# Attention outputs kept with heads on the rows: sums by quarter arrays, small transfers and one reciprocal per branch

### Which function is being tuned?

```python
a1 = _attn(q, k1, v1, causal=True)
a2 = _attn(q, ks, vs, causal=False)      # 32 selected tokens
a3 = _attn(q, kw, vw, causal=True)
g = gate[:, :, None, None, None]
out = g[:, 0] * a1 + g[:, 1] * a2 + g[:, 2] * a3
out = out.transpose(0, 2, 1, 3).reshape(B, T, N_HEAD * V_HEAD)
return out @ w_proj
```

### What was edited?

The values of branches one and three lose their column of ones. Each product with values takes four heads, each with 32 columns of values in a quarter of the array, and then the same with 32 columns of ones, so that the sums stand on 32 equal rows for each head. ScalarE copies values and sums into `o1` or `o3`; the sums fall in one of two slots. For each group of heads a transfer takes one row of sums per head into `den` (16 rows in all). VectorE inverts `den` once a branch (`B_r1`, `B_r3`), four transfers spread every row over 32 rows of `rb`, and VectorE multiplies output, gate and inverse in one operation over 1024 columns. The selected branch is normalised ahead of its product (`B_n2`), and its product comes out with heads on the rows too. `B_out` reads the sum directly; the steps `B_o1:n`, `B_o3:n` and `B_oT` on TensorE and the additions on GpSimd go. `ORDER` is a new one.

```diff
@@ -65,27 +64,27 @@
 ORDER = steps("""
-    B_v:0 B_krope A_norm B_q:0 F1_norm A_xT A_qkv:0 A_split:0 B_qT:0 F1_xT B_gate B_krT B_q:1 B_rank B_kn:0
-    F1_h:0 A_turn:0 B_q:2 B_qT:1 B_q:3 B_max1:0 A_turn:1 A_qkv:1 A_split:1 B_max1:1 A_turn:2 F1_h:1 A_turn:3
-    B_qT:2 F1_h:2 B_max1:2 A_turn:4 B_qT:3 B_pos B_q:4 B_max1:3 B_q:5 A_turn:5 B_q:6 A_turn:6 B_max1:4 A_turn:7
-    B_w:0 A_max:0 A_max:1 B_qT:4 B_max1:5 A_max:2 A_max:3 A_max:4 B_qT:5 A_max:5 A_max:6 A_max:7 B_q:7 A_max:8
-    B_wT:0 A_max:9 B_kn:1 A_max:10 B_qT:6 A_max:11 A_m B_v:1 B_w:1 B_soft A_t:0 B_max1:6 A_t:1 A_t:2 B_qT:7
-    B_max1:7 B_sel B_max1:8 B_max1:9 B_keep A_t:3 B_max1:10 A_t:4 B_max1:11 A_t:5 B_w:2 B_ks B_m1 A_pv:0 B_w:3
-    B_w:4 B_ksT B_t1:0 B_wT:1 F1_out A_t:6 B_t1:1 B_t1:2 B_w:5 A_t:7 B_pv1:0 A_t:8 A_t:9 B_max3:0 B_o1:0 A_t:10
-    A_t:11 B_wT:2 B_max3:1 B_t1:3 A_pv:1 B_w:6 B_wT:3 B_vw:0 B_t1:4 A_o B_max3:2 B_max3:3 B_t1:5 B_wT:4 B_max3:4
-    A_yT B_t1:6 B_pv1:1 A_out B_t1:7 B_t1:8 B_wT:5 B_s2T:0 B_wT:6 F0_norm B_w:7 B_s2T:1 B_max3:5 B_t1:9 B_t1:10
-    B_max3:6 B_o1:1 B_wT:7 B_max3:7 B_max3:8 B_t1:11 B_max3:9 F0_xT B_max3:10 B_max3:11 F0_h:0 B_m3 B_s2:0
-    F0_h:1 F0_h:2 B_pv1:2 B_pv1:3 B_t3:0 B_s2:1 B_t3:1 B_o1:2 B_vs B_vw:1 B_p2:0 F0_out B_p2:1 B_t3:2 B_t3:3
-    B_norm B_pv3:0 B_t3:4 B_pv2:0 B_xT B_t3:5 B_o3:0 B_t3:6 B_t3:7 B_o1:3 B_t3:8 B_pv3:1 B_pv2:1 B_pv2:2 B_pv3:2
-    B_o3:1 B_small B_t3:9 B_rms B_t3:10 B_t3:11 B_pv2:3 B_pv3:3 B_o3:2 B_nT B_o3:3 B_imp B_oT:0 B_oT:1 B_out
+    A_norm B_q:0 F1_norm B_q:1 B_kn:0 A_xT B_q:2 B_qT:0 B_v:0 A_qkv:0 F1_xT B_krope A_split:0 B_q:3 B_krT
+    A_qkv:1 B_keep B_qT:1 B_qT:2 B_vw:0 A_turn:0 B_rank A_split:1 A_turn:1 F1_h:0 A_turn:2 A_turn:3 F1_h:1
+    B_qT:3 A_turn:4 B_max1:0 B_q:4 B_max1:1 A_turn:5 B_max1:2 A_turn:6 B_pos A_turn:7 B_max1:3 B_q:5 A_max:0
+    A_max:1 B_w:0 B_vw:1 A_max:2 A_max:3 B_qT:4 B_sel B_q:6 B_wT:0 A_max:4 A_max:5 A_max:6 A_max:7 B_q:7 A_max:8
+    F1_h:2 B_kn:1 A_max:9 A_max:10 B_qT:5 A_max:11 B_max1:4 B_qT:6 B_v:1 A_m B_qT:7 B_max1:5 B_max1:6 B_w:1
+    A_t:0 B_max1:7 A_t:1 A_t:2 B_max1:8 F1_out B_max1:9 A_t:3 B_max1:10 A_t:4 B_max1:11 B_wT:1 A_t:5 B_gate B_m1
+    B_ks B_w:2 B_soft A_pv:0 B_w:3 B_t1:0 B_t1:1 B_max3:0 B_t1:2 A_t:6 B_wT:2 A_t:7 B_w:4 A_t:8 B_pv1:0 B_max3:1
+    A_t:9 A_t:10 B_ksT B_max3:2 A_t:11 B_wT:3 B_w:5 A_pv:1 B_t1:3 B_w:6 B_max3:3 B_t1:4 B_max3:4 B_t1:5 A_o
+    B_wT:4 B_w:7 B_t1:6 A_yT B_max3:5 B_s2T:0 A_out B_t1:7 B_wT:5 B_wT:6 B_t1:8 F0_norm B_max3:6 B_t1:9 B_wT:7
+    B_pv1:1 B_t1:10 B_max3:7 B_max3:8 B_s2T:1 B_max3:9 F0_xT B_max3:10 B_t1:11 B_max3:11 F0_h:0 B_vs B_m3
+    B_pv1:2 B_s2:0 B_s2:1 B_pv1:3 F0_h:1 B_t3:0 B_r1 B_t3:1 B_n2:0 F0_h:2 B_t3:2 B_t3:3 B_t3:4 B_t3:5 B_pv3:0
+    F0_out B_t3:6 B_norm B_t3:7 B_n2:1 B_t3:8 B_pv3:1 B_t3:9 B_xT B_o1 B_t3:10 B_t3:11 B_small B_pv3:2 B_pv3:3
+    B_p2:0 B_p2:1 B_rms B_r3 B_imp B_pv2:0 B_pv2:1 B_o3 B_out B_nT
 """)
 _HEADS = dict(A_max=1, B_max1=1, B_max3=1, B_s2=1)
 _T = dict(A_t=1, B_t1=1, B_t3=1)
 PIECES = 3
-_ACT = "A_xT A_turn A_pv A_yT F0_xT B_xT B_small B_imp B_nT B_m1 B_m3 B_kn B_v B_krT B_qT B_vw B_wT B_sel B_ksT B_s2T B_pv1 B_pv3 B_p2 B_oT F1_xT"
+_ACT = "A_xT A_turn A_pv A_yT F0_xT B_xT B_small B_imp B_nT B_m1 B_m3 B_kn B_v B_krT B_qT B_vw B_wT B_sel B_ksT B_s2T B_pv1 B_pv3 B_p2 F1_xT"
 _DVE = "A_qkv A_m A_out F0_h F0_out B_gate B_q B_w B_pos B_ks B_vs B_out F1_h F1_out " \
-    "A_o B_o1 B_pv2 B_o3"
+    "A_o B_pv2"
 EMPTIED_BY = {**dict.fromkeys(_ACT.split(), "act"), **dict.fromkeys(_DVE.split(), "dve")}
 _NORM = dict(A_norm=1, F0_norm=1, B_norm=1, F1_norm=1)
...
@@ -104,9 +103,11 @@
     "tanh": {"F0_h": 1, "F1_h": 1},
     "roped": dict(B_q=1, B_w=1, B_ks=1), "krope": {"B_krope": 1},
     "z_exp": {"B_soft": 1}, "picked": {"B_rank": 1}, "onehot": {"B_pos": 1},
-    "p2": {"B_s2": 1}, "summed": {"B_pv2": 1, "B_o3": 1},
+    "p2": {"B_s2": 1}, "weighed": {"B_n2": 1},
+    "gathered_even": {"B_pv1": 8, "B_pv3": 8}, "gathered_odd": {"B_pv1": 8, "B_pv3": 8}, "inverted": {"B_r1": 1, "B_r3": 1}, "spread": {"B_r1": 16 * G, "B_r3": 16 * G},
+    "summed": {"B_o1": 1, "B_o3": 1},
 }
-CHAINS = {"dve_step": 65, "pool_step": 6}
+CHAINS = {"dve_step": 46, "pool_step": 6}
 def total(sem, order):
...
@@ -371,16 +372,16 @@
                 return sem, 0
             return sem, -total(sem, walk.before[walk.before.index((name, n)) + 1:])
+        def gathered(g):
+            return "gathered_odd" if g % 2 else "gathered_even"
+
+        def done_gathered(name, g):
+            return 8 * (2 * (g // 2) + 2) + begun(gathered(g), (name, 0))
+
         def bank_heads(piece):
             g, t = divmod(piece, PIECES)
             return (range(G * g, G * g + G), P) if t == 0 else (range(G * g + 2 * t - 2, G * g + 2 * t), T)
-
-        def ob_of(source, g):
-            return walk.among((source, g), ("B_pv1", "B_pv3")) % 2
-
-        def heads_of(v, tb):
-            return v[:, tb, 0:H * (VD + 1)].rearrange("p (h d) -> p h d", h=H)
         def half_of_probs(t_name, g):
...
@@ -466,7 +467,21 @@
                     sp.dma_start(k1T[0:ROPE, :, :], krT[0:ROPE, :].unsqueeze(1).broadcast_to((ROPE, H, T)))\
                         .then_inc(s["k_spread"], 16)
-                part_of = dict(A_out=a_out, F1_out=f1_out, B_m1=lambda _: shift("B_m1"), B_m3=lambda _: shift("B_m3"),
+                def gather(name, g):
+
+                    sp.wait_ge(*at(i, *emptied(name, g)))
+                    sums = (o1 if name == "B_pv1" else o3)[:, NG + g % 2, :]
+                    sp.dma_start(den[G * g:G * g + G, :], sums[0:P:VD, :]).then_inc(s[gathered(g)], 16)
+
+                def spread(name):
+
+                    sp.wait_ge(*at(i, "inverted", done("inverted", name)))
+                    for g in range(NG):
+                        sp.dma_start(rb[:, g, :], den[G * g:G * g + G, :].unsqueeze(1).broadcast_to((G, VD, T)))                            .then_inc(s["spread"], 16)
+
+                part_of = dict(A_out=a_out, F1_out=f1_out, B_pv1=lambda g: gather("B_pv1", g),
+                               B_pv3=lambda g: gather("B_pv3", g), B_r1=lambda _: spread("B_r1"), B_r3=lambda _: spread("B_r3"),
+                               B_m1=lambda _: shift("B_m1"), B_m3=lambda _: shift("B_m3"),
                                B_krT=spread_keys)
                 for name, n in walk.order:
                     if name in part_of:
...
@@ -573,24 +588,15 @@
                     pe.wait_ge(*at(i, "probs", done("probs", use["t"], PIECES * g + 2)))
                     b = fill(name, g)
                     pr = probs[:, half_of_probs(use["t"], g), :, :]
-                    for u in range(2):
+                    for sums in (False, True):
                         for tb in range(TB):
-                            for k in range(2):
-                                j = 2 * u + k
-                                c = (G * g + j) * (VD + 1)
-                                weights = pr[:, 0, j * P:(j + 1) * P] if tb else pr[:, 1 + u, k * T:(k + 1) * T]
-                                mm = pe.matmul(b[VB * k:VB * (k + 1), u * T + tb * P:(u + 1) * T],
-                                               use["v"][:, tb, c:c + VB], weights,
+                            for j in range(G):
+                                weights = pr[:, 0, j * P:(j + 1) * P] if tb else \
+                                    pr[:, 1 + j // 2, (j % 2) * T:(j % 2 + 1) * T]
+                                stationary = ones[:, 0:VD] if sums else use["v"][:, tb, G * g + j, :]
+                                mm = pe.matmul(b[VD * j:VD * (j + 1), sums * T + tb * P:(sums + 1) * T],
+                                               stationary, weights,
                                                start=(tb == 0), stop=(tb == 1), skip_group_check=True)
-                    filled(mm)
-
-                def b_o(name, g, source):
-
-                    b = fill(name, g, needs=emptied(source, g))
-                    for u in range(2):
-                        for tb in range(TB):
-                            mm = pe.transpose(b[:, (2 * tb + u) * P:(2 * tb + u + 1) * P],
-                                              ob[:, ob_of(source, g), u, tb * P:(tb + 1) * P], ident[:, :])
                     filled(mm)
                 def a_pv(u):
...
@@ -803,20 +809,20 @@
                 def b_p2(tb):
                     b = fill("B_p2", tb)
-                    pe.wait_ge(*at(i, "p2", tb + 1))
+                    pe.wait_ge(*at(i, "weighed", tb + 1))
                     for g in range(NG):
                         mm = pe.transpose(b[:, g * P:(g + 1) * P],
-                                          part[:, 1, tb, G * g:G * g + G, :].rearrange("p h d -> p (h d)"), ident[:, :])
-                    filled(mm)
-
-                def b_pv2(g):
-                    if g == 0:
+                                          p2[:, tb, G * g:G * g + G, :].rearrange("p h d -> p (h d)"), ident[:, :])
+                    filled(mm)
+
+                def b_pv2(n):
+
```

(140 more changed lines are left out.)

### What does the profiler show before the change?

How to read it: one execution, slowest core, us unless ns; L and a number is a source line. 1 busy time by engine, 2 the same in 40 slices (tenths; PEclk the granted TensorE clock), 3 DMA queues, 4 the chain that set the end, 5 groups by cost and what they waited for, 6 DMA issues and landing times.

```text
span 4619.5 us, 91248 instructions
## 1 busy us (share of the span) xinstructions
PE 4126.0 (89%) x29991; PEld 2959.5 (64%) x30311; DVE 2654.6 (57%) x7096; ACT 1997.1 (43%) x3564; POOL 879.3 (19%) x1544
## 2 busy tenths in 40 slices
PE   3889999889999889998899989899998899988998
PEld 1566666666666666666666666666666666666666
DVE  3565565565566555565655655655665655656554
ACT  1444444444444444444444444444444444444443
POOL 0121111212112211112221122111122211122111
PEclk8899999989999899998999999999999999999999
DMA  1000000000000000000000000000000000000000
GB/s 46 12 12 12 10 7 13 12 12 13 4 13 13 12 12 13 4 13 13 11 13 4 13 13 12 12 13 4 13 13 12 12 13 4 13 13 11 13 12 4
DMA packets 69577, 54.55 MB, mean 12 GB/s; under 512 B 15664, under 2 KB 68656, under 8 KB 69104
## 3 DMA queue, kind: packets, MB, share of 16 engines
q1 hardware_dynamic: 69104, 48.10, 4.6%
HBM read 9.29 MB, written 4.19 MB: 3 GB/s over the span
## 4 chain that ended last, share of the span: by engine, by line
PE 76%; issue 10%; DVE 8%; DMA 3%; ACT 2%; POOL 1%; SPq 0%; POOLq 0%; DVEq 0%; ACTq 0%
PE sk L565 17%; PE by_act L582 8%; PE sq L549 6%; PE by_dve L624 6%; PE by_act L629 5%; PE sq L552 4%; PE sk L568 4%; PE by_act L664 3%; DMA k1T<-shift_b 3%; PE by_dve L592 2%; PE by_act L608 2%; PE by_dve L647 2%; PE by_dve L653 2%; PE by_dve L640 2%; PE by_act L537 2%
## 5 line engine op out<-in xcount | busy, mean ns | idle before, releaser
L943 ACT ACTIVATE probs<-sk 128x512 f32<-128x512 f32 x1152 | 676.9, 596 | 669.7 <-PE sk L568 598.8
L1398 POOL TENSOR_TENSOR full<-full,swapped 128x256 f32<-128x256 f32 x512 | 371.6, 726 | 1704.8 <-DVE swapped L1173 1702.3
L1121 DVE TENSOR_REDUCE negs_b<-sq 128x2 f32<-128x512 f32 (+1 forms) x768 | 519.2, 688 | 191.8 <-PE sq L552 175.8
L1170 DVE TENSOR_TENSOR full<-by_dve,cosx 128x384 f32<-128x384 f32 x512 | 284.4, 556 | 394.8 <-PE by_dve L624 373.3
L565 PE MATMUL sk<-qT,kwT 128*128 128x128 f32 (+1 forms) x2048 | 401.5, 330 | 0.3 <-DMA qT<-shift_b 0.3
L565 PE MATMUL sk<-qT,k1T 128*128 128x128 f32 (+1 forms) x2048 | 394.8, 327 | 0.4 <-DMA qT<-shift_b 0.4
L1376 POOL TENSOR_TENSOR rstd<-var,minus_half 128x2 f32<-128x2 f32 (+1 forms) x161 | 123.6, 768 | 1398.8 <-DVE var L1109 1363.6
L552 PE MATMUL sq<-mask_q,ident_h 128*128 128x256 bf16 (+1 forms) x1152 | 366.4, 318 | 0.0
L568 PE MATMUL sk<-mask_k,ident_h 128*128 128x256 bf16 (+1 forms) x1152 | 357.6, 310 | 0.0
L565 PEld LDWEIGHTS sk<-qT,k1T 128*128 128x128 f32 x2048 | 308.8, 191 | 41.6 <-issue 15.5
L629 PE MATMUL by_act<-ident,full 128*96 128x128 f32 x2048 | 323.3, 282 | 5.9 <-ACT k1T L982 3.7
(11 more groups left out here) (227 smaller groups left out, 7738.6 us busy)
## 6 DMA issues: line engine op xcount, KB each, us to landing
k1T<-shift_b SPq DMA_DIRECT2D x32, 1024.0 KB, 7.8
x<-L_attn_a_x SPq DMA_DIRECT2D x32, 128.0 KB, 2.0
out<-y SPq DMA_DIRECT2D x32, 128.0 KB, 1.8
qT<-shift_b SPq DMA_DIRECT2D x64, 16.0 KB, 2.1
wselk<-L_attn_b_w_selk SPq DMA_DIRECT2D x1, 512.0 KB, 5.8
wwink<-L_attn_b_w_wink SPq DMA_DIRECT2D x1, 512.0 KB, 5.8
wlora<-L_attn_b_w_dq_rope SPq DMA_DIRECT2D x1, 384.0 KB, 4.5
before<-c_before SPq DMA_DIRECT2D x1, 256.0 KB, 2.7
```

What stands on the lines that cost most here:

```text
L943: act.activation(probs[:, half_of_probs(use["t"], g), t, :], sk[n % 2][:, :], ACT.Exp, scale=use["scale"]).then_inc(s["probs"], 1)
L1121: dve.tensor_reduce(dst[:, int(m % PIECES > 0), first + hs[0]:first + hs[-1] + 1], sq[n % 2][:, :].rearrange("p (j w) -> p j w", w=w), AX_ ...
L1170: dve.tensor_tensor(dst, v, cosines.unsqueeze(1).broadcast_to((P, G, DB)), ALU.mult)
L1398: pool.tensor_tensor(dst, dst, swapped[:, begun("roped", (name, n)) % 2, :, :], ALU.add)\
```

### What were the times without the change?

| | us |
|---|---|
| median of 3 runs | 4606.04 (4594.32 to 4610.07) |
| the profiled execution, its own time / span | 4621.32 / 4619.5 |
| TensorE busy | 4126.0 (89%) |
| VectorE busy | 2654.6 (57%) |
| ScalarE busy | 1997.1 (43%) |
| GpSimd busy | 879.3 (19%) |
| L582, 64-wide products with values: 4096 matmuls busy | 519.1, 0.127 each |
| L608, 32-wide products with values in attention A: 2048 matmuls busy | 133.2, 0.065 each |
| L818, products of the selected branch: 512 matmuls busy | 76.8, 2.4 a pass |
| L808, transposes of the selected branch: 256 busy | 38.5, 1.2 a pass |
| waits of L537 (transposes) for the first norms `xn` of VectorE, in all | 142.1, the longest 34.4 |

### What was expected?

TensorE, busy 89% of the span, was taken to bound the kernel almost everywhere. Per pass -6.2 + 6 + 0.4 (last transposes after the projection) - 1 = -0.8 us, -26 us in 32, gave 4580 us, range 4490 to 4690.

### Did it help?

The kernel now needs 5.9% more time.

The changed kernel takes 4881.59 us (median of 4 runs, 4879.01 to 4887.15), the kernel before 4608.06 us beside it. The ratio is 1.0589, with a 95% interval of 1.0543 to 1.0635: 5.9% slower, outside the range that was given. From one output projection to that of the next pass it is 147.6 us, (4866.4 - 289.7) / 31 by the first and last start of L862, and it was 139.4 us, (4602.7 - 281.0) / 31.

A forecast was written before the change was run, and what follows sets the result against it.

The forecast's parts named there:

- Less matmul time: On TensorE: turning of the outputs gone, 158.8 us in L592 and 36.6 us in L854; products with values cost nothing new.
- A serial chain at the end of the pass: Between last product with values and output projection: copy, gathering, reciprocal, spreading, two VectorE operations, some 11.8 us; projection 6 us later.
- four transfers of 128 KB: In the chain at the end of the pass, after the reciprocal: four transfers estimated to take 4.5 us.
- TensorE would idle about 9 us there: At the end of each pass, ahead of the output projection: TensorE stands idle about 9 us.
- The strongest way to slower: Spreading takes 7 us, long idle keeps the clock low into the next pass: pass grows 3 us, kernel 4700 us.
- Branch one's chain: Branch one's steps for its inverse sums, within the pass: has room and should be hidden, so no time added.
- About 1 us a pass back from the new order: First norm leads the pass, with matmuls between it and its transposes: about 1 us a pass comes back.
- the saving of 6.2 us in the rest of the pass: Six of eight L592 turnings gone (3.7 us), selected branch's work moved into the wait (3.6 us); after overlap, 6.2 us.

### Why was the prediction wrong?

The main cause of the measured outcome is the spreading of branch three's inverse sums. Four transfers of 128 KB, each copying 4 rows of the on-chip memory to 32 rows each, kept a mean of 3.5 of the 16 DMA engines busy and took 17.1 us in the pass that was timed, on the chain that the output projection waits for. With that spreading left out the changed kernel took 4365 us; with the spreading transfers of both branches started from 16 rows each it took 4423 us, and the DMA engines' mean busy share in the spreading rose from 0.22 to 0.76; as written it takes 4882 us. The kernel before takes 4608 us. That starting from few rows makes the spreading slow is shown. Whether the few busy engines or the reading of few rows holds it is open: with each row spread by a transfer of its own, over three times as many engines were busy, and it still took 15.9 us.

- Less matmul time. The prediction counted the turning of the outputs as gone (195 us) and the products with 32 columns of values and of ones as free. The second is right: those products went from 519.1 to 525.8 us. TensorE's busy time fell from 4126.0 to 3879.7 us, but part of that is the new order's: with the spreading transfers started from 16 rows it was busy 3876.1 us, and 3972.4 us when the old order was put back as well. So the new way of dividing saved some 154 us of it.
- A serial chain at the end of the pass, which the projection waits for. Right as a mechanism and in most links: the copy itself took 0.6 us, the reciprocal of 256 elements a row 1.73 us where 1.8 was worked out, and the two VectorE operations 1.28 and 1.23 us where 1.2 was estimated. With the spreading down to 5.3 us the whole chain took 12.4 us where 11.8 was given; in the changed kernel it took 26.4 us.
- "four transfers of 128 KB (estimate 4.5 us, between 2.1 us and the 7.8 us of the 1 MB transfer)". This is the step that failed. It placed the transfers by their bytes, between a small one and one that starts from 64 rows, though they start from 4. They took 17.1 us. With slowest dimensions (the outermost count of a transfer, here its source rows) of 4, 8 and 16 the same bytes took 17.1, 9.2 and 5.3 us. Their transfers had 4, 8 and 16 small packets each, and the DMA shares in the middle were 0.22, 0.43 and 0.76, so that more engines worked where more rows were read. More engines are not the whole of it, as the 15.9 us of the one-row transfers at a share of 0.83 in the middle show.
- TensorE would idle about 9 us there. It idled 21.2 us ahead of the projection alone. The strongest way to slower that was named, a longer spreading and a lower clock behind it, was the right one, but with 7 us for the spreading it was priced at less than half. In the long idle the granted clock was 0.50, and it was 0.60 over the 3 us in which the projection ran: its 16 matmuls took 3.47 us where they took 2.05 us before. Over the kernel that group is busy 118.2 us instead of 101.6, a small part of the loss.
- Branch one's chain "should be hidden". Only partly. VectorE stood 242 us for the spreading of branch one, and the gathering transfers of branch three, issued to the same queue behind it, took up to 2.9 us to issue. ScalarE waited 99.3 us for them and TensorE 52.0 us for ScalarE. At the end of the pass it was 4.7 us from the last product with values to the reciprocal, where copy and gathering were given 2.7; with all spreading transfers started from 16 rows it was 2.5 us.
- About 1 us a pass back from the new order. Mis-sized, and in the kernel's favour: with the spreading repaired, putting the old order back cost 302 us, 9.4 us a pass, though some of that may come from where the new steps were put. Only the wait for the first norm had been read for it (72 us of the 302), and not those for attention A's maxima, the exponentials and the spread keys.

So the two largest errors had opposite signs: the spreading cost 12.6 us a pass more than was given, 403 us in 32 passes, and the order gave back up to 270 us more than was given. The first is the one that made the kernel slower. The later reciprocal adds 64 us (2.0 us a pass). These three bring the 4580 us of the prediction to 4777; the remaining 105 us, 3.3 us a pass, were not traced. Most of them also stand in the run with the spreading started from 16 rows and the old order: with its chain of 12.4 us and without the order's 1 us the prediction's sum would give about 4630 us, and it took 4725 us. Either the saving of 6.2 us in the rest of the pass was set too high, or the places of the new steps cost it.

With a spreading of 5.3 us, near the 4.5 us assumed, the kernel ran 4.1% faster than before with the new order and 2.4% slower with the old one. What would have made the change pay is the order, and for that the prediction had 1 us a pass.

### What carries over to other kernels?

Before a transfer is put on the path, look at more than its bytes, which alone misjudged its time here: at how many rows it starts from and how many of the 16 DMA engines work on it. The same 512 KB in four transfers took 17.1 us from 4 rows each (a mean of 3.5 engines busy), 9.2 us from 8 (a share of 0.43) and 5.3 us from 16 (0.76). Splitting such a transfer into one for each source row gained little (15.9 us for 17.1). If the data already stand on several equal rows, start from more of them; going from 4 source rows a transfer to 16 cost nothing in the reciprocal here, 1.75 us on 64 rows against 1.73 on 16. And a new order of the steps is a change of its own: price each wait that it moves, or measure the two parts apart.

### What did the runs show of the hardware that was not expected?

- Four transfers within the on-chip memory, 512 packets of 1 KB in all, took 17.1, 9.2 and 5.3 us from 4, 8 and 16 source rows a transfer, with DMA shares of 0.22, 0.43 and 0.76 in the middle: 35 GB/s (mean of 12 us), 78 GB/s (mean of 5 us) and 144 GB/s (3.5 us). Each transfer had 4, 8 and 16 small packets beside its data. With that as its number of engines, a packet took 0.12 us of an engine in all three, an estimate from the differences of the times.
- Sixteen transfers that each spread a single row to 32 rows ran at 33 GB/s over the 16 us, though the DMA share was 0.67, and took 15.9 us; the same bytes from 16 rows a transfer took 5.3 us.
- The issues behind slow transfers took longer. The first two issues of the spreading took 0.58 and 0.59 us and the next two 3.6 and 3.4 us, and gathering transfers of 4 KB behind such a spreading took up to 2.9 us to issue instead of 0.5. That a queue was full is an inference.
